# A graph-attention layer on one core: the one-hot of a group's destinations, built at the head of VectorE's step instead of after the carries

## The chip, the core and the metric

The program runs on one core of a Trainium2 chip. The core's engines work side by side, each through its own list of instructions: TensorE (PE, with PEld for its weight loads), VectorE (DVE), ScalarE (ACT), GpSimd (POOL) and SyncE (SP), which here only issues transfers. They meet by semaphores: an instruction adds to one when it is done, another waits until it has reached a number. The metric is the device time of one execution in microseconds (us), the median of some runs.

## The reference

Two graph layers with a normalisation behind each. Layer 0, which the change touches, is attention over edges (4 heads of 32), on 12,500 nodes of 128 features and 200,000 edges sorted by destination, with every node joined to itself as well:

```python
xl = (x @ W_l).reshape(N, HEADS, C)
xr = (x @ W_r).reshape(N, HEADS, C)
h = xl[src] + xr[dst]
e = jnp.einsum('ehc,hc->eh', jax.nn.leaky_relu(h, NEG_SLOPE), att)
emax = jax.ops.segment_max(e, dst, num_segments=N)
p = jnp.exp(e - emax[dst])
denom = jax.ops.segment_sum(p, dst, num_segments=N)
alpha = p / denom[dst]
msg = alpha[:, :, None] * xl[src]
out = jax.ops.segment_sum(msg, dst, num_segments=N).reshape(N, HID) + bias
```

Then the input is added and the sum normalised. Layer 1 sums gathered node features and edge features by destination and passes the sums through two matrix products. Everything is float32.

## The kernel before

The edges are cut into 196 groups of 1024, each laid out as 8 tiles of 128 edges. Layer 0 is one sweep over the groups (some 114 to 3017 us of the span), unrolled by four; layer 1 is a second sweep. As the edges are sorted, a group's destinations lie in a window of 128 nodes (further windows, where they don't, are looped over). So "fetch the row of my destination" and "sum by destination" are products with one-hot matrices: `node_of` (nodes by edges) and `edge_of` (edges by nodes).

The sweep is a pipeline written out by hand. Each engine has a `step(g, near)`, and in step g it works on several groups at once, in a fixed order:

- **DVE**: `maxima(g)` adds the logits when PE's products are there (L1178) and scans the maxima along the runs of equal destinations (L1180, L1182); `further_one_hots(g + 1)` ends with the small L1154; `carry(g - 1)` adds what the last window passes on to the first message (L1201, L1204); `across(g)` scans the maxima across the partitions (L1210 to L1214) and signals `carry_ready`; `first_of(g + 2)` (L1134); `edge_one_hot(g - 1)` takes the destinations relative to the window (L1220, signals `dst_taken0`), waits for that instruction's own end, and builds the one-hot (L1223, signals `edge_of_made`); `prepare(g + 1)` makes the penalties (L1164, signals `src_taken0`, to L1169); `shift(g)` waits for `carry_back` and subtracts the maxima (L1244 to L1253); a piece of the merge, a side job in four phases that normalises finished rows; `weigh(g)` multiplies the gathered rows by the weights (L1190, signals `rows_free0`, so the gather buffer is free again); another piece of the merge.
- **PE**: `sources(g + 1)` (L790, waits for the gathered rows); two transposes of the maxima (L893, L894); `targets(g + 1)` (L799, with `node_of`); two transposes back (L899, L900, wait for `carry_ready`, signal `carry_back`); in one phase the merge's products (L599); `sum_up(g - 1)` (L841, waits for `edge_of_made`, then L831, L832); `attend(g + 1)` (L825, signals `products_ready`, for which L1178 waits); `pick_last(g - 1)` (L863); in one phase the merge's residual (L599).
- **ACT**: relu (L968), the distance of each destination from the window's nodes (L1023), the exponentials (L1005 to L1007), the copy of the sums and their way out (L982, L989), and the one-hot `node_of` (L1030).
- **SP**: its step for group s issues `load_group(s)`: `dst_near` (L686), `dst_row` (L688, 513 KB), then the window's rows of `xr_table` (L724), then `load_sources(s + 1)`: `src_idx` (L695). L686 waits for `dst_taken0` and so, through the ring of four buffers, for L1220 of DVE's step s - 3; L695 waits in the same way for `src_taken0`, for L1164 of DVE's step s - 3. In one step of four, three loads of the merge (L565) come ahead of L686, behind a wait for PE.
- **POOL**: for each group 8 gathers of 128 rows (L757), after a wait for that group's `src_idx` and one for `rows_free0` of the group four before it. Nothing else.

The one-hot's two instructions and the semaphore between them:

```python
v.tensor_tensor(dst_rel[:, 0:n_of], dst_near[s][:, 1:n_of + 1], ...,
                ALU.subtract).then_inc(S("dst_taken0"), 1)
wait_alone(v, v_waits, S("dst_taken0"), g.times(1, U + 1))
```

Of the kernel before, what the change touches and what calls it, by code (L numbers as in the profile page):

```python
# [140 lines left out]
def further_windows(eng, n, span, body):  # L141

    eng.reg_mov(n, 1)
    with eng.While(lambda: eng.snap(n) <= eng.snap(span[1])):
        body()
        eng.reg_add(n, n, 1)


def wait_alone(eng, waits, sem, value):


    eng.wait_ge(sem, value)
    eng.sem_inc(waits, 1)
# [20 lines left out]
def build(nc, a, out, edges, groups, blocks):  # L174
# [8 lines left out]
    def tiles(g):  # L183

        return tiles_of_last if g.j is None and g.c == groups - 1 else T

    ctx = ExitStack()
    with ctx:
# [77 lines left out]
        def in_tiles(t, n=T):  # L266

            return t[:, 0:n * P].rearrange("n (t p) -> n p t", t=n)
# [22 lines left out]
        def S(name):  # L291
            if name not in sems:
                sems[name] = nc.alloc_semaphore(name)
            return sems[name]
# [275 lines left out]
        def merge_phase(g):  # L570

            return 0 if not g.at_least(1) else (g.c - 1) % U + 1
# [125 lines left out]
        with nc.Block() as block:  # L698
# [386 lines left out]
            def _(v):  # L1085
# [44 lines left out]
                def first_of(g):  # L1130

                    s = g.c % U
                    v.wait_ge(S(f"row_in0{s}"), g.use(16, 16))
                    v.tensor_tensor(first_node[:, s:s + 1], node_id[:, 0:1], firsts[:, bass.ds(g.times(1), 1)], ALU.add)\  # L1134
                     .then_inc(S("first_made"), 1)

                def further_one_hots(g, span):

                    s = g.c % U
                    first, to = first_node[:, s:s + 1], tiles(g) * P  # L1140
                    ids = dst_row[s][:, 1:1 + to].rearrange("n (p t) -> n p t", t=tiles(g))

                    def further():
                        v.reg_add(n_hide, n_hide, 1)
                        wait_alone(v, v_waits, S("node_of_made"), g.times(1, 1))
                        wait_alone(v, v_waits, S("node_more_used"), count(n_hide))
                        v.tensor_scalar(first, first, float(P), None, ALU.add).then_inc(S("more_chain"), 1)
                        v.wait_ge(S("more_chain"), count(n_hide))
                        v.tensor_scalar(in_tiles(node_more, tiles(g)), ids, first, None, ALU.is_equal).then_inc(S("node_more_made"), 1)
                        wait_alone(v, v_waits, S("node_more_made"), count(n_hide))  # L1150

                    wait_alone(v, v_waits, S("first_made"), g.times(1, 1))
                    further_windows(v, n, span, further)
                    v.tensor_tensor(last_node[:, s:s + 1], first, dst_row[s][:, to:to + 1], ALU.is_equal)  # L1154
# [5 lines left out]
                def prepare(g):  # L1160

                    big, n = dst_big[g.c % 2], tiles(g)
                    v.wait_ge(S("big_made"), g.times(1, 1))
                    v.tensor_tensor(by_head(pens_of(g), n)[:, :, 1:n], big[:, 1:n].unsqueeze(1).to_broadcast([P, H, n - 1]),  # L1164
                                    big[:, 2:n + 1].unsqueeze(1).to_broadcast([P, H, n - 1]), ALU.subtract)\
                     .then_inc(S("src_taken0"), 1)
                    v.tensor_scalar(pen_first[g.c % 2][:, 0:n], big[:, 1:n + 1], big[:, 0:1], -1.0, ALU.subtract, ALU.mult)
                    v.tensor_scalar(pen_last[g.c % 2][:, 0:n], big[:, 1:n + 1], big[:, n + 1:n + 2], None, ALU.subtract)
                    v.tensor_tensor(is_last[g.c % 2][:, 0:n], big[:, 1:n + 1], big[:, 2:n + 2], ALU.not_equal)\  # L1169
                     .then_inc(S("pens_made"), 1)  # L1170

                def maxima(g):

                    soft.at(g.times(SOFT_LINKS))
                    v.wait_ge(S("products_ready"), g.times(1, 1))
                    pens, n = pens_of(g), tiles(g)
                    linear = rows[g.c % U][:, 0:n, D:DW].rearrange("p t h -> p h t")
                    v.tensor_tensor(by_head(logit, n), by_head(products, n), linear, ALU.add).then_inc(S("logits_made"), 1)  # L1178
                    v.wait_ge(S("logits_made"), g.times(1, 1))
                    soft.link(v.tensor_tensor_scan(fwd[:, 0:H * n], pens[:, 0:H * n], logit[:, 0:H * n], -BIG,  # L1180
                                                   ALU.add, ALU.max))
                    v.tensor_tensor_scan(run[:, 0:H * n][:, ::-1], pens[:, :0:-1], fwd[:, 0:H * n][:, ::-1], -BIG,  # L1182
                                         ALU.add, ALU.max).then_inc(S("run_ready"), 1)
# [33 lines left out]
                def edge_one_hot(g, span):  # L1217

                    s, n_of = g.c % U, tiles(g)
                    v.tensor_tensor(dst_rel[:, 0:n_of], dst_near[s][:, 1:n_of + 1], firsts[:, bass.ds(g.times(1), 1)].to_broadcast([P, n_of]),  # L1220
                                    ALU.subtract).then_inc(S("dst_taken0"), 1)
                    wait_alone(v, v_waits, S("dst_taken0"), g.times(1, U + 1))
                    one_hot = lambda k: v.tensor_tensor(edge_of[k][:, 0:n_of, :], dst_rel[:, 0:n_of].unsqueeze(2).to_broadcast([P, n_of, P]),  # L1223
                                                        near_row.unsqueeze(1).to_broadcast([P, n_of, P]), ALU.is_equal)

                    def further():
                        v.reg_add(n_sum, n_sum, 1)
                        wait_alone(v, v_waits, S("edge_more_used"), count(n_sum))
                        one_hot(1).then_inc(S("edge_more_made"), 1)
                        wait_alone(v, v_waits, S("edge_more_made"), count(n_sum))  # L1230
                        v.tensor_scalar(dst_rel[:, 0:n_of], dst_rel[:, 0:n_of], -float(P), None, ALU.add)\
                         .then_inc(S("rel_chain"), 1)
                        wait_alone(v, v_waits, S("rel_chain"), count(n_sum))

                    further_windows(v, n, span, further)
                    one_hot(0).then_inc(S("edge_of_made"), 1)
# [55 lines left out]
                def step(g, near):  # L1292
                    last = g + -1
                    more = not (g.j is None and g.c >= groups)
                    if not g.at_least(1):
                        prepare(g)
                        first_of(g)
                        homes_of_merges()
                        first_of(g + 1)
                        starts_of_steps()  # L1300
                        further_one_hots(g, near(g))
                    if more:
                        maxima(g)
                    if not (g.j is None and g.c + 1 >= groups):
                        further_one_hots(g + 1, near(g + 1))
                    if g.at_least(1):
                        carry(last)
                    if more:
                        across(g)
                    if not (g.j is None and g.c + 2 >= groups):  # L1310
                        first_of(g + 2)
                    if g.at_least(1):
                        edge_one_hot(last, near(last))
                    if not (g.j is None and g.c + 1 >= groups):
                        prepare(g + 1)
                    if more:
                        shift(g)
                    phase, m = merge_phase(g), merge_of(g)
                    if phase == 1:
                        merge_in(m, 0, 1)  # L1320
                    if phase == 2:
                        merge_stats(m, 0, "m_a")
                    if phase == 3:
                        merge_gamma(m, 0)
                        clear_neighbours(m)
                    if phase == 4:
                        merge_stats(m, 0, "m_b")
                    if more:
                        weigh(g)
                    if phase == 1:  # L1330
                        merge_weigh(m, 0, 1)
                    if phase == 2:
                        merge_root(m, 0, 1, "m_a")
                    if phase == 4:
                        merge_root(m, 0, 1, "m_b")
# [503 lines left out]
```

## Time and profile before

| | |
|---|---|
| median of 3 runs | 5601.17 us (5585.71 to 5614.44) |
| the profiled execution, its own time | 5592.59 us |
| its span | 5590.8 us |
| PE busy | 3380.3 us, 60% of the span |
| PEld busy | 2783.1 us, 50% |
| DVE busy | 2123.4 us, 38% |
| ACT busy | 1581.1 us, 28% |
| POOL busy | 2993.1 us, 54% |
| mean granted clock of TensorE, share of full speed | 0.782 |

The durations come from the profiled execution; 1.8 us of its time lie outside its span. An engine counts as busy while an instruction of it runs; issuing a transfer isn't counted, but POOL's gathers are. In a timeline the bracket at the end of a line tells how long the engine was idle before it and what the profile takes for the event that ended the wait; "issue" means that nothing is seen to have been waited for, "remote" that the releaser isn't seen.

### The profile page before, as it was taken

Reading aid. Unit: us, or ns where it says so; the run is one execution under the profiler, and the core shown is the slowest. Engines: PE = TensorE matmul, PEld = TensorE weight load, DVE = VectorE, ACT = ScalarE, POOL = GpSimd, SP = SyncE. Lnnn points to the kernel's source line nnn. Section 1 sums busy time; section 2 is a strip of 40 time slices with the busy share of each in tenths; the row PEclk is TensorE's granted clock in tenths of the full one; section 3 lists DMA queues with packets and bytes.
Section 4 is the critical chain, followed back from the end, with each engine's and each line's share of the span. In section 5 each row is a group of like instructions: output and inputs, shape, how many; then the busy total and the mean of one; then the engine's idle time right before and its main releaser. Section 6 shows DMA issues by size and latency. Waiting matters only on the chain. (4 is left out here: it accounts for less than half of the span.)

```text
span 5590.8 us, 80598 instructions
## 1 busy us (share of the span) xinstructions
PE 3380.3 (60%) x19219; PEld 2783.1 (50%) x19220; DVE 2123.4 (38%) x8183; ACT 1581.1 (28%) x3438; POOL 2993.1 (54%) x3200
## 2 busy tenths in 40 slices
PE   7677766667676766766765555555455555555455
PEld 5555544445454544545543454545454545545455
DVE  5555545445455545545545222222222222222222
ACT  4334433334343433433432111111111111111111
POOL 3555554545545544545542655555565565555554
PEclk8877878778777888888777777777777777777777
DMA  6333333333333333333333333333333333333332
GB/s 192 91 89 95 92 85 92 88 84 98 89 90 90 93 87 89 91 85 94 93 89 64 99 90 92 92 92 93 90 94 91 93 93 92 93 92 93 89 92 76
DMA packets 446503, 518.20 MB, mean 93 GB/s; under 512 B 198373, under 2 KB 346536, under 8 KB 446472
## 3 DMA queue, kind: packets, MB, share of 16 engines
q1 hardware_dynamic: 272374, 268.22, 16.5%
q0 software_dynamic: 100032, 208.27, 15.2%
q10 hardware_dynamic: 74066, 41.37, 2.5%
q8 instruction: 12, 0.20, 0.0%
q14 instruction: 19, 0.16, 0.0%
HBM read 470.23 MB, written 47.29 MB: 93 GB/s over the span
## 5 line engine op out<-in xcount | busy, mean ns | idle before, releaser
L757 POOL DMA_INDIRECT rows<-xl_table,src_idx x1563 | 1489.3, 953 | 1421.1 <-DVE wmsg L1190 602.9
L1542 POOL DMA_INDIRECT rows<-x_table,src_idx x1563 | 1486.3, 951 | 1087.5 <-issue 601.5
L1595 PE MATMUL ph<-ident,relu_h 128*128 128x128 f32 x196 | 84.0, 429 | 1114.2 <-DVE relu_h L1742 731.7
L1595 PEld LDWEIGHTS ph<-ident,relu_h 128*128 128x128 f32 x196 | 33.2, 169 | 1165.2 <-DVE relu_h L1742 754.1
L799 PE MATMUL ph<-node_of,xr_win 128*128 128x512 f32 (+1 forms) x782 | 512.1, 791 | 8.8 <-issue 7.9
L841 PE MATMUL pA<-wmsg,edge_of 128*128 128x136 f32 x3126 | 422.9, 290 | 85.6 <-issue 52.5
L863 PE MATMUL pA<-win,last_node 128*1 128x136 f32 x392 | 97.5, 340 | 620.1 <-ACT win L982 510.9
L1636 ACT ACTIVATE relu_h<-ph,b 128x128 f32<-128x128 f32 x196 | 71.9, 367 | 1365.6 <-PE ph L1600 917.8
L968 ACT ACTIVATE relu_h<-ph 128x512 f32<-128x512 f32 x391 | 231.9, 596 | 784.2 <-PE ph L799 504.8
L841 PEld LDWEIGHTS pA<-wmsg,edge_of 128*128 128x128 f32 x3126 | 395.0, 197 | 95.2 <-issue 91.6
L825 PE MATMUL pT<-att_heads,relu_h 128*128 128x48 f32 x3126 | 381.7, 272 | 66.9 <-issue 64.4
L1023 ACT ACTIVATE node_of<-dst_row,first_node 128x1024 f32<-128x1024 int32 x196 | 405.3, 2068 | 3.2 <-DVE first_node L1134 2.5
L825 PEld LDWEIGHTS pT<-att_heads,relu_h 128*128 128x128 f32 x3126 | 374.5, 195 | 55.7 <-issue 47.8
L790 PE MATMUL ph<-ident,rows 128*128 128x128 f32 x1563 | 315.9, 369 | 54.8 <-issue 53.8
L863 PEld LDWEIGHTS pA<-win,last_node 128*1 128x1 f32 x392 | 20.9, 80 | 658.6 <-issue 655.9
L1178 DVE TENSOR_TENSOR logits<-pT,rows 128x32 f32<-128x32 f32 x196 | 39.5, 201 | 733.5 <-remote 647.4
L790 PEld LDWEIGHTS ph<-ident,rows 128*128 128x128 f32 x1563 | 258.7, 192 | 118.1 <-issue 113.4
L1564 PE MATMUL pT<-node_of,dst_row 128*128 128x128 f32 x1558 | 299.8, 374 | 0.0
L1564 PEld LDWEIGHTS pT<-node_of,dst_row 128*128 128x128 f32 x1558 | 295.8, 292 | 0.5
L1737 DVE TENSOR_TENSOR xr<-xr,pA 128x128 f32 x98 | 28.3, 289 | 681.1 <-DMA dst_row<-in_dst 675.0
L1564 PE MATMUL pA<-edge_of,dst_row 128*128 128x128 f32 x1568 | 285.9, 359 | 0.6 <-issue 0.4
L799 PEld LDWEIGHTS ph<-node_of,xr_win 128*128 128x128 f32 x782 | 189.8, 269 | 189.8 <-issue 177.2
(197 smaller groups left out, 6296.2 us busy)
## 6 DMA issues: line engine op xcount, KB each, us to landing
dst_row<-in_dst SPq DMA_DIRECT2D x195, 513.0 KB
dst_row<-in_edge_attr SPq DMA_DIRECT2D x195, 512.0 KB
rows<-xl_table,src_idx POOLq DMA_INDIRECT x1563
rows<-x_table,src_idx POOLq DMA_INDIRECT x1563
sums_table<-win ACTq DMA_DIRECT2D x196, 68.0 KB
xr_win<-xr_table SPq DMA_DIRECT2D x196, 64.0 KB
relu_h<-x_table SPq DMA_DIRECT2D x196, 64.0 KB
out_x<-relu_h ACTq DMA_DIRECT2D x196, 64.0 KB
```

Source lines behind the costliest of these rows:

```text
L757: pool.indirect_dma_start(rows[s][:, t, 0:DW], None, xl_table[:, :], bass.IndirectOffsetOnAxis(ap=src_idx[s][:, t:t + 1], axis=0))\
L790: pe.matmul(h[:, t, :], rows[s][:, t, 0:D], ident[:, :], start=(t % 4 == 0), stop=False, is_transpose=True)
L799: return [pe.matmul(h[:, k:min(k + 4, tiles(g)), :], xr_of[:, :], by_tile[:, k:min(k + 4, tiles(g)), :], start=False, stop=stop) for k in ...
L825: ins = pe.matmul(out_t[:, t, :], relu_h[0][:, t, :], att_heads[:, :], start=(t == 0), stop=(t == tiles(g) - 1))
L841: ins = pe.matmul(pA[k][:, 0:WC], edge_of[k][:, t, :], w[:, t, :], start=(t == 0), stop=(t == tiles(g) - 1))
L863: pe.matmul(pick, last_node[:, g.c % U:g.c % U + 1], win[:, :], start=True, stop=True)\
L968: act.activation(relu_h[0][:, k:to, :], ph[0][:, k:to, :], ACT.Relu, scale=1.0 - GAT_SLOPE)\
L1023: act.activation(in_tiles(node_of[g.c % 2], tiles(g)), ids, ACT.Abs, scale=-1.0, bias=first_node[:, s:s + 1])\
L1542: pool.indirect_dma_start(rows[s][:, t, 0:D], None, x1_table[:, :], bass.IndirectOffsetOnAxis(ap=src_idx[s][:, t:t + 1], axis=0))\
L1564: ins = pe.matmul(bank, m[:, t, :], one_hot[:, t, :], start=(k == 0 and t == 0), stop=(k == 1 and t == n - 1))
L1595: pe.transpose(across_bank, x1_slot[s], ident[:, :]).then_inc(S("x1_across"), 1)
L1636: act.activation(of, z_bank, ACT.Identity, bias=b1[:, 0:1])
```

## The change

DVE's step calls `edge_one_hot(last, ...)`, where `last` is group g - 1, right after `further_one_hots` and ahead of `carry(last)` and `across(g)`, instead of behind `first_of(g + 2)`. For the last two groups it stays where it was. No instruction is added or taken away, and the other engines' lists are the same.

```diff
--- before.py
+++ after.py
@@ -1303,13 +1303,16 @@
                         maxima(g)
                     if not (g.j is None and g.c + 1 >= groups):
                         further_one_hots(g + 1, near(g + 1))
+                    one_hot_first = g.j is not None or 1 <= g.c < groups - 1
+                    if one_hot_first:
+                        edge_one_hot(last, near(last))
                     if g.at_least(1):
                         carry(last)
                     if more:
                         across(g)
                     if not (g.j is None and g.c + 2 >= groups):
                         first_of(g + 2)
-                    if g.at_least(1):
+                    if g.at_least(1) and not one_hot_first:
                         edge_one_hot(last, near(last))
                     if not (g.j is None and g.c + 1 >= groups):
                         prepare(g + 1)
```

## Rows read from the trace of the kernel before

**Rows 1.** Windows, layer 0's sweep: PE, PEld, DVE, ACT, POOL busy, clock, DMA share, GB/s

```profile
114.00:3017.00 2903.00, 1976.14 (x10787) 1456.13 (x10786) 1471.80 (x6135) 1132.38 (x2381) 1468.88 (x1542) 0.80 0.34 89
```

**Rows 2.** L1178 by itself, whole span: least/median/most ns, first and last start

```profile
L1178 DVE TENSOR_TENSOR logits<-pT,rows x196: 161/202/209, 114.6 to 3016.9; 128x32 f32<-128x32 f32 x195, 128x12 f32<-128x12 f32 x1
```

**Rows 3.** Timeline of DVE, 1537 to 1610: start, duration, form [idle before <-releaser]

```profile
1538.60 0.20 DVE L1178 TENSOR_TENSOR logits<-pT,rows 128x32 f32<-128x32 f32 x1 [13.81 <-remote]
...
1548.20 0.20 DVE L1178 TENSOR_TENSOR logits<-pT,rows 128x32 f32<-128x32 f32 x1 [0.29 <-PE pT L825]
...
1560.90 0.20 DVE L1178 TENSOR_TENSOR logits<-pT,rows 128x32 f32<-128x32 f32 x1 [1.34 <-remote]
...
1574.38 0.20 DVE L1178 TENSOR_TENSOR logits<-pT,rows 128x32 f32<-128x32 f32 x1 [0.36 <-remote]
...
1599.29 0.20 DVE L1178 TENSOR_TENSOR logits<-pT,rows 128x32 f32<-128x32 f32 x1 [12.86 <-remote]
```

**Rows 4.** Timeline of POOL, 1522 to 1604, same columns

```profile
1548.72 0.95 POOL L757 DMA_INDIRECT rows<-xl_table,src_idx  x1 [12.51 <-DVE wmsg L1190]
...
1557.52 0.95 POOL L757 DMA_INDIRECT rows<-xl_table,src_idx  x1 [0.30 <-issue]
1562.59 0.95 POOL L757 DMA_INDIRECT rows<-xl_table,src_idx  x1 [4.12 <-DMA src_idx<-in_src]
...
1576.52 0.95 POOL L757 DMA_INDIRECT rows<-xl_table,src_idx  x1 [4.20 <-DMA src_idx<-in_src]
...
1595.36 0.95 POOL L757 DMA_INDIRECT rows<-xl_table,src_idx  x1 [0.30 <-issue]
```

**Rows 5.** Timeline of PE, 1560 to 1600

```profile
1587.82 0.20 PE L825 MATMUL pT<-att_heads,relu_h 128*128 128x48 f32 x1 [1.18 <-issue]
```

**Rows 6.** Waits, 700 to 2900: total us, times, longest

```profile
DVE logits L1178 <- remote: 517.1, 56, 16.5
...
POOL rows L757 <- DVE wmsg L1190: 482.6, 44, 14.5
...
POOL rows L757 <- DMA src_idx<-in_src: 244.0, 67, 4.6
...
PE pA L841 <- DVE edge_of L1223: 23.2, 26, 1.6
```

**Rows 7.** Waits of SP's queue, 700 to 2900

```profile
SPq L686 <- DVE dst_rel L1220: 565.6, 73, 21.5
```

**Rows 8.** Timeline of SP, 1537 to 1584

```profile
1566.19 0.33 SPq L686 DMA_DIRECT2D dst_near<-in_dst  x1
...
1573.98 0.27 SPq L695 DMA_DIRECT2D src_idx<-in_src  x1
1578.97 0.33 SPq L686 DMA_DIRECT2D dst_near<-in_dst  x1
...
1582.10 0.01 SPq L695 DMA_DIRECT2D src_idx<-in_src  x1
```

**Rows 9.** Timeline of DVE, the step of 1538.60

```profile
1539.64 0.28 DVE L1201 TENSOR_TENSOR carried<-pA,r_exp 1x132 f32<-1x132 f32 x1
...
1541.20 0.14 DVE L1210 COPY carry_f<-carry_f 4x1 f32<-4x1 f32 x1 [0.97 <-PE pT L894]
...
1542.14 0.15 DVE L1220 TENSOR_TENSOR dst_rel<-dst_near,firsts 128x8 f32<-128x8 int32 x1
...
1543.91 0.18 DVE L1164 TENSOR_TENSOR step_pen<-dst_big 128x28 f32<-128x28 f32 x1
...
1544.36 0.18 DVE L1244 TENSOR_TENSOR from_f<-pT,pen_first 128x32 f32<-128x32 f32 x1
```

**Rows 10.** Timeline of PE, 1538 to 1549

```profile
1543.81 0.20 PE L900 MATMUL pT<-ident,carry_b 4*128 4x4 f32 x1
```

**Rows 11.** Timeline of ACT, 1538.5 to 1549

```profile
1544.33 2.09 ACT L1023 ACTIVATE node_of<-dst_row,first_node 128x1024 f32<-128x1024 int32 x1
```

**Rows 12.** Lines of DVE, 700 to 2900: busy, mean ns | idle before, releasers

```profile
L1210 DVE COPY carry_f<-carry_f 4x1 f32<-4x1 f32 x147 | 20.6, 140 | 170.8 <-PE pT L894 110.8 <-issue 34.3 <-remote 25.5
```

## The prediction

> **What bounds the kernel now.** I read the busy table first, then the windows of each layer, the list of waits of a long middle stretch of layer 0, and last the timelines of DVE, POOL, SP, PE and ACT over five steps. The edit touches layer 0 only. There no engine is full: in 2903 us PE is busy 1976, DVE 1472, POOL 1469 [rows 1]. So the length of a step is set by a chain, and the reader is to see which one. Call t0 the moment at which DVE adds the logits (L1178), the first work of its step. Over 195 steps a step takes (3016.9-114.6)/195 = 14.88 us [rows 2], but no step looks like that: the four steps that I follow take 9.60, 12.70, 13.48 and 24.91 us [rows 3]. What separates them is POOL. Its gathers (L757) come 1.26 us apart, 8 to a group.
>
> Step 1538.60, short: no gather starts until 1548.72 [rows 4]. Steps 1548.20 and 1560.90, middle: one group is gathered, for instance from 1548.72 to 1557.52 + 0.95 = 1558.47, and DVE goes on at 1560.90, 2.43 later. Step 1574.38, long: POOL begins at 1576.52 and runs two groups without a break, the last gather from 1595.36 to 1596.31. PE's last product, the one that L1178 waits for, starts at 1587.82 [rows 5], yet L1178 starts at 1599.29, some 11 us after it and 2.98 after the last gather. So while POOL gathers without a pause, what PE signals reaches DVE late, near the end of the run. That is how I read the 517.1 us in which L1178 waits for "remote" [rows 6]: the trace names no releaser there because PE is long done. The Trainium skill, "Perfetto Trace Analysis", section "Tensor Engine Instruction (MATMUL, LD_WEIGHTS)", says that the end shown for a matmul is computed, and that the update pushed when PSUM has acknowledged the writes, and its spreading, lie outside the profiled window; a lag of this kind can hide there, though no row shows what it consists of.
>
> **What decides whether a run doubles.** A group's gathers need its list of sources (src_idx, L695 on SP) and a free buffer (weigh, L1190). In the stretch of 147 steps [rows 12] POOL waits 44 times for L1190 and 67 times for src_idx [rows 6]; the other 36 groups join the run before. The three counts reproduce the stretch: 44 x 9.60 + 67 x 13.09 + 36 x 24.91 = 2196 of 2200 us (13.09 is the mean of the two middle steps). And src_idx is late for a reason that sits on SP. SP issues dst_near, dst_row, the window and then src_idx in program order, and dst_near waits for L1220, in 73 of the steps as the last thing, 565.6 us in all [rows 7]. In the middle step of 1560.90 the run begins at 1562.59 and ends 9.75 later, 1572.34; dst_near goes at 1566.19, 3.60 us after the run began, and src_idx at 1573.98, behind its end [rows 8]. In the long step dst_near goes at 1578.97, 2.45 after the run's start, and src_idx only 3.13 later, at 1582.10, well inside the run. So SP is slowed from a few us into a run until its end: src_idx either gets out early and its group joins the run, or comes after it. About 1 us decides between 13 and 25 us.
>
> **The change part by part.**
> 1. Work. L1220 and L1223 are the same two instructions on the same data; nothing is added. From L1220 to L1164 is 1.77 us [rows 9], and this block goes ahead of L1201, L1210 and the rest.
> 2. What is pushed back on DVE. L1201 goes 1.77 later; nobody reads its result before PE's sums, which come behind carry_ready. L1210 idles 0.97 ahead of 1541.20 for PE's transposes, so it comes at 1541.20 - 0.97 + 1.77 = 1542.00, 0.80 later. Carry_ready is then 0.80 later too, near 1542.9, and what waits for it (L899, just ahead of L900) stands in PE's order behind products that run to 1543.8; L900 starts at 1543.81 [rows 10]. Price 0, hidden by the products L799; if that cover went, 0.80 a step.
> 3. What comes forward on DVE. L1164 follows L1210 by the L1210-L1220 distance of 0.94, so 1542.94 for 1543.91. L1244 must await L900 (1543.81 + 0.20), so at most 0.35 is won, and the exponentials behind it queue on ACT after L1023, which runs from 1544.33 to 1546.42 [rows 11]. Gain 0.
> 4. PE no longer waits for the one-hot (L841, 23.2 us in 147 steps [rows 6]): at best -23.2 x 195/147 = -31 us. In long and middle steps PE then waits longer elsewhere, so I count 0 there and keep -31 as a bound.
> 5. DVE's gap ahead of L1210, 170.8 us in 147 steps [rows 12], is filled by the block. Were all of it on the path: -170.8 x 195/147 = -227. By points 2 and 3 it isn't.
> 6. SP. L1220 moves from t0 + 3.54 to about where L1201 stands, t0 + 1.04: SP's dst_near, dst_row and window go 2.5 us earlier, in all but one step of four (where three loads of the merge stand ahead of them in SP's order, and part of the gain is lost). No instruction is queued past another on SP, and none on POOL. src_idx is released by L1164 at t0 + 4.34 instead of t0 + 5.31. This is the term that no first look at DVE shows.
>
> **The sum.** In a step whose run starts 0.5 us after t0, dst_near would go some 0.7 us after the run's start (3.60 in the middle step, 2.45 in the one that doubled). SP is then through its first three loads before it is slowed, and src_idx goes at about t0 + 4.75 and lands inside the run of 9.75 us. So nearly every middle step turns into a long one. A long run fetches two groups, the step after it finds POOL idle, and steps alternate short, long. From rows 3 and 4: short, from 1538.60 to the run's start, 1548.72, is 10.12; long, from the run's start 1576.52 to 1599.29, is 22.77; together 32.89 for two groups, 16.45 each against 14.97 now. The steps with the merge's loads ahead of dst_near could stay single, but in the alternation they fall into the short place after a while; I leave one step in ten, 15 of 147, single. 15 x 13.09 + 66 x 32.89 = 2367 us against 2200: +167, times 195/147 is +222 us. Against the profiled execution's own 5592.59 us this is **5815 us**; the median of the runs is 8.6 higher, less than the spread of the three runs, and I leave it out. With half of the middle steps (33) left the sum gives +107 x 1.327 = +142, 5735; with none left 73.5 x 32.89 = 2417, +289, 5882. These bound the likeliest case.
>
> **The rivals.**
> (a) Slower by another road, chance 0.13. PE's carry_back (L900, t0 + 5.2) falls later into a run that starts at t0 + 0.5, and is held like L825. Then weigh waits for the run's end, and no run can double. A step is 0.52 (1548.20 to 1548.72) + 9.75 (eight gathers) + 2.04 (from 1572.34, a run's end, to 1574.38) + 3.84 (L1244 to the next L1178, 1544.36 to 1548.20) = 16.15; 147 x 16.15 = 2374, +174, times 195/147 +231: 5824. For it: L825 is held in the same way. Against it: in both middle steps DVE got past L1244 in time, else their 13 us could not be.
> (b) No change, chance 0.15. The mixture of steps stays as it is, as src_idx hangs on L1164, whose release moves by 0.97 only, and just PE's wait for the one-hot goes: -31, about 5562. The Trainium skill, "Perfetto Trace Analysis", section "Optimization Strategy", gives the rule behind the edit: find the gaps of the busiest engine, find which instruction ends them, and let that one start sooner. PE is the busiest engine and the one-hot ends 26 of its gaps; by this rule the 31 us are the gain. Row and rule agree on the gap, and by the rule the sum would be -31 and by mine +222.
> (c) The other side, faster, chance 0.13. SP is slowed already when dst_near is released, since the runs begin before t0 once steps are even, and src_idx lands a pause behind every run. Then all steps are single: 147 x 13.09 = 1924, -276, times 195/147 -366: 5227. It decides from the point at which src_idx lands later than one gather spacing (1.26 us) behind the last gather. For it: the middle step is the commonest now, 67 of 147. Against it: an earlier release can't make SP later by itself.
> (d) DVE's gap is on the path after all (point 5): 5366, chance 0.07.
> That the change doesn't do what it says is excluded by its condition: it holds for 194 of the 196 groups, all but the last two.
>
> **How the numbers follow.** My forecast has 0.52, with (a) slower is 0.65. A measurement here can tell some 0.5%, 28 us: (b) lies at its edge and I count it as no change, 0.15; (c) and (d) faster, 0.20. The range reaches from 5555 (b, a little beyond) to 5890 (nothing single left), and holds the forecast, (a) and (b), 0.80. The own range of the likeliest case is 5735 to 5882.
>
> **What would show it.** Of POOL's waits in the same stretch, those for src_idx should fall from 67 to about 15 and those for L1190 rise from 44 to about 66; steps should alternate near 10 and 23 us; dst_near should stand near t0 + 1.2, src_idx inside the run; L1178's wait for "remote" should grow from 517 us; the gap ahead of L1210 should all but vanish, and L841's wait for the one-hot with it; layer 1 should not move. Wrong: src_idx still the common wait (b, c), steps near 16 with no doubled run (a), or a shorter stretch with the same mixture (d).

## The result and the profile after

The changed kernel takes 5656.73 us, the kernel before 5601.58 (medians of 22 runs each): a ratio of 1.0097, 95% interval 1.0075 to 1.0119. So it is slower by 1.0%, 55 us, where the forecast had 4.0%, 222 us. The profiled execution's span is 5649.7 us, 58.9 more than before, and the growth lies in layer 0. Its sweep, L1178 by itself:

```profile
L1178 DVE TENSOR_TENSOR logits<-pT,rows x196: 171/202/208, 114.9 to 3079.1; 128x32 f32<-128x32 f32 x195, 128x12 f32<-128x12 f32 x1
```

From first to last that is 2964.2 us where it was 2902.3 [rows 2], 61.9 more: 15.20 a step for 14.88. TensorE's granted clock in the sweep is 0.81, for 0.80 before [rows 1], so it is not the clock. The waits of the stretch from 700 to 2900 us (total, times, longest):

```profile
POOL rows L757 <- DVE wmsg L1190: 711.6, 91, 15.6
DVE logits L1178 <- remote: 544.7, 50, 16.2
...
PE pT L899 <- DVE carry_b L1214: 90.9, 71, 5.9
...
DVE sums L653 <- remote: 66.6, 16, 4.8
...
DVE from_f L1244 <- remote: 52.6, 17, 6.1
...
POOL rows L757 <- DMA src_idx<-in_src: 31.6, 11, 4.3
```

Against [rows 6] the reader is to see three things. POOL's wait for src_idx went from 67 times to 11, near the forecast, but its wait for weigh (L1190) rose from 44 to 91, much more than the short steps explain. L841's wait for the one-hot is gone from the list, and in its place L899 waits 90.9 us for the carries, where the same list of before has:

```profile
PE pT L899 <- DVE carry_b L1214: 7.1, 3, 3.6
```

And on DVE two waits without a releaser have grown, at L653 from 16.7 us and at L1244 from 10.5, both for something that PE made.

Two steps show how this hangs together. The timeline of DVE in the changed kernel (start, duration, form, idle before):

```profile
2224.52 0.20 DVE L1178 TENSOR_TENSOR logits<-pT,rows 128x32 f32<-128x32 f32 x1 [1.37 <-issue]
...
2225.70 0.17 DVE L1220 TENSOR_TENSOR dst_rel<-dst_near,firsts 128x8 f32<-128x8 int32 x1
...
2228.02 0.13 DVE L1210 COPY carry_f<-carry_f 4x1 f32<-4x1 f32 x1
...
2233.34 1.21 DVE L1190 TENSOR_TENSOR wmsg<-rows,pT 128x1024 f32<-128x1024 f32 x1
...
2236.42 0.20 DVE L1178 TENSOR_TENSOR logits<-pT,rows 128x32 f32<-128x32 f32 x1
...
2246.85 0.50 DVE L653 BATCH_NORM_STATS2 sums<-ph 128x6 f32<-128x128 f32 x2 [4.34 <-remote]
...
2247.86 1.21 DVE L1190 TENSOR_TENSOR wmsg<-rows,pT 128x1024 f32<-128x1024 f32 x1
...
2249.66 0.20 DVE L1178 TENSOR_TENSOR logits<-pT,rows 128x32 f32<-128x32 f32 x1
```

The timelines of POOL and then of SP in the same steps:

```profile
2223.29 0.95 POOL L757 DMA_INDIRECT rows<-xl_table,src_idx  x1 [15.57 <-DVE wmsg L1190]
...
2232.07 0.95 POOL L757 DMA_INDIRECT rows<-xl_table,src_idx  x1 [0.30 <-issue]
2235.45 0.95 POOL L757 DMA_INDIRECT rows<-xl_table,src_idx  x1 [2.43 <-DVE wmsg L1190]
...
2244.26 0.95 POOL L757 DMA_INDIRECT rows<-xl_table,src_idx  x1 [0.30 <-issue]
2249.88 0.95 POOL L757 DMA_INDIRECT rows<-xl_table,src_idx  x1 [4.67 <-DVE wmsg L1190]
```

```profile
2225.89 0.33 SPq L686 DMA_DIRECT2D dst_near<-in_dst  x1
...
2233.17 0.03 SPq L695 DMA_DIRECT2D src_idx<-in_src  x1
2237.94 0.33 SPq L686 DMA_DIRECT2D dst_near<-in_dst  x1
...
2242.51 0.01 SPq L695 DMA_DIRECT2D src_idx<-in_src  x1
```

And that of PE:

```profile
2229.11 0.19 PE L899 MATMUL pT<-ident,carry_f 4*128 4x4 f32 x1 [1.20 <-DVE carry_b L1214]
...
2242.21 1.02 PE L599 MATMUL ph<-sums,ident 128*128 128x256 f32 x4
```

The block stands where the change puts it: L1220 at t0 + 1.18, dst_near (L686) at t0 + 1.37. In the first step the run began at 2223.29, 1.23 ahead of t0, so dst_near goes 2.60 into it, and src_idx goes at 2233.17, just behind its end (2232.07 + 0.95 = 2233.02). The earlier release didn't bring it into the run. In the second step src_idx goes at 2242.51, well ahead of the run's end at 2244.26 + 0.95 = 2245.21. Still the run doesn't double: the next gather starts 4.67 us later and waits for L1190. For the run began at 2235.45, 0.97 **ahead** of t0 = 2236.42, right behind the weigh of the step before (2233.34 + 1.21 = 2234.55). L653 then stands for PE's L599, whose products end at 2243.23; DVE moves 3.62 later, 1.64 behind the run's end; weigh is queued behind it and is over at 2249.07, and only then are there gathers again. In the first step the carries alone do something: L1210 now comes 3.50 us after L1178 with no idle time before it, so L899 waits 1.20 us. A step of before in the same place of the four, also with a run that started ahead of it, has L1210 at 1.65, and without idle time too:

```profile
2284.80 0.20 DVE L1178 TENSOR_TENSOR logits<-pT,rows 128x32 f32<-128x32 f32 x1 [1.34 <-issue]
...
2286.45 0.14 DVE L1210 COPY carry_f<-carry_f 4x1 f32<-4x1 f32 x1
```

To count this over the sweep I sorted DVE's steps 8 to 189 by POOL: short, the last run was over within 5 us of t0; doubled, the next group's gathers follow the run within 1.7 us; single, the rest. Counts and mean lengths, worked out from the timelines:

```
              short        single       doubled     a single run starts    weigh ends
before     42 x 10.67   95 x 12.98   45 x 22.75     t0 + 0.34              run's end + 0.38
after      46 x 11.49   86 x 13.10   50 x 22.28     t0 - 0.91              run's end + 2.46
```

The sums are 2705 and 2769 us, 64 more in 182 steps: nine single steps gave way to four short and five doubled ones (4 x 10.67 + 5 x 22.75 - 9 x 12.98 = +40), short steps are 0.82 longer (+38), single ones 0.12 longer (+10) and doubled ones 0.47 shorter (-23). In the steps that aren't short src_idx was issued inside the run in 35 of 140 before and in 87 of 136 after. All the other 49 after the change are single steps: in the median single step dst_near still goes 2.60 us into the run (3.64 before), as the run itself starts earlier. Weigh ended behind the run in 48 of the 95 single steps of before, and in 76 of the 86 after.

The short steps were hardly slowed, they moved. The steps go in fours, as the merge's phases do. Before, 31 of the 45 doubled steps are in phase 2 and 27 of the 42 short ones in phase 3, at 10.20; after, 29 of 50 doubled are in phase 3 and 29 of 46 short ones in phase 4, at 11.82, where the 14 short ones of before took 11.56.

### The profile page after: what moved, and what is told of

It is laid out like the page before. It is cut to its first block and busy times, and to the rows that moved or that the text cites. A ratio compares the mean times of both kernels' runs of the same rounds, so it can differ in the third digit from the quotient of the medians.

```text
span 5649.7 us, 80598 instructions
## 1 busy us (share of the span) xinstructions
PE 3353.0 (59%) x19219; PEld 2753.3 (49%) x19220; DVE 2128.1 (38%) x8183; ACT 1577.5 (28%) x3438; POOL 2998.7 (53%) x3200
## 5 line engine op out<-in xcount | busy, mean ns | idle before, releaser
L799 PE MATMUL ph<-node_of,xr_win 128*128 128x512 f32 (+1 forms) x782 | 478.2, 744 | 16.9 <-issue 13.3
L841 PE MATMUL pA<-wmsg,edge_of 128*128 128x136 f32 x3126 | 435.6, 296 | 34.8 <-issue 32.2
L841 PEld LDWEIGHTS pA<-wmsg,edge_of 128*128 128x128 f32 x3126 | 406.9, 202 | 44.4 <-issue 40.3
L1178 DVE TENSOR_TENSOR logits<-pT,rows 128x32 f32<-128x32 f32 x196 | 39.5, 201 | 786.4 <-remote 713.9
L790 PE MATMUL ph<-ident,rows 128*128 128x128 f32 x1563 | 286.2, 343 | 47.9 <-issue 47.1
L790 PEld LDWEIGHTS ph<-ident,rows 128*128 128x128 f32 x1563 | 236.5, 179 | 106.0 <-issue 100.8
L1567 PEld LDWEIGHTS pA<-edge_of,dst_row 128*128 128x128 f32 x1568 | 275.3, 272 | 5.2 <-issue 3.4
```

What stands on the lines that cost most here:

```text
L790: pe.matmul(h[:, t, :], rows[s][:, t, 0:D], ident[:, :], start=(t % 4 == 0), stop=False, is_transpose=True)
L799: return [pe.matmul(h[:, k:min(k + 4, tiles(g)), :], xr_of[:, :], by_tile[:, k:min(k + 4, tiles(g)), :], start=False, stop=stop) for k in ...
L841: ins = pe.matmul(pA[k][:, 0:WC], edge_of[k][:, t, :], w[:, t, :], start=(t == 0), stop=(t == tiles(g) - 1))
L1567: ins = pe.matmul(bank, m[:, t, :], one_hot[:, t, :], start=(k == 0 and t == 0), stop=(k == 1 and t == n - 1))
```

## The experiments

Each ratio is to the kernel before on the same chip, with its 95% interval. The chips differ (before took 5689 us on one, 5602 on another), so the ratios are compared, not the times.

**The release alone, and the order with a late release.** e1 moves only L1220 (`relative`):

```diff
+                    if g.at_least(1):
+                        relative(last)
                     if g.at_least(1):
                         carry(last)
```

> Only the subtraction L1220, whose end releases SP's dst_near, goes to the head of DVE's step; the one-hot L1223 stays behind the carries. Theory now held: the early release does make src_idx come in time and runs of gathers double, and what kept that from the changed kernel is that its carries come 1.8 us later, so that weigh, not src_idx, is late. Then this kernel doubles more runs than the change (over 60 of 182 steps; 45 before, 50 after the change) and is slower than it: 5680 to 5815 us. Rival 1 (the forecast on record: the release is everything, the later carries cost nothing): 5815. Rival 2 (the release does nothing, the later carries are the whole loss): as before, 5600 within 28.

5788.35 for 5689.01: ratio 1.0172 (1.0127 to 1.0216). Slower than the change, as expected, but not by the road expected: 43 steps double, not over 60, fewer than in before (50 short at 12.46, 89 single at 13.6, 43 doubled at 23.59). Src_idx is inside the run in 77 of 132. So each kind of step is longer than in the trace of before (which is from a chip 1.6% faster), and no run here splits that up. One cause can be seen, a signal held by a run that started early. A step of e1, DVE and then PE (L1248 is L1244 there):

```profile
1851.56 0.20 DVE L1178 TENSOR_TENSOR logits<-pT,rows 128x32 f32<-128x32 f32 x1 [0.91 <-PE pT L825]
...
1860.14 0.19 DVE L1248 TENSOR_TENSOR from_f<-pT,pen_first 128x32 f32<-128x32 f32 x1 [4.32 <-remote]
```

```profile
1854.99 0.20 PE L900 MATMUL pT<-ident,carry_b 4*128 4x4 f32 x1
```

PE's transpose back is over at 1855.19, and DVE gets to know it 4.95 us later. So the release alone costs all that the change costs and more, and rival 2, that it does nothing, falls.

e2 keeps the changed order, but SP waits for L1134:

```diff
-            sp.wait_ge(S("dst_taken0"), g.times(1, 1))
+            if g.at_least(1):
+                sp.wait_ge(S("first_made"), g.times(1, 0))
```

> The change as it is, but SP's dst_near waits for L1134, behind the carries, about where it was released before. Theory now held: POOL waits for src_idx again in some 60 of 147 steps of the stretch from 700 to 2900 us (67 before, 11 after the change), and the later carries cost what they cost by themselves, 0 to 0.6 us a step: 5600 to 5700. Rival 1: the time of before, 5600 within 28. Rival 2: the time of the change, 5657 within 28.

Ratio 0.9948 (0.9918 to 0.9978), a little **faster** than before. I had expected no gain; rival 1, the time of before within 28 us, just holds, as the medians lie 21 us apart. dst_near goes at t0 + 4.52 in the median step, later than before (4.11) and than in the change (1.46), and 36 steps double for 45. With the order of the change and a late release the whole loss is gone, so it comes with the time of the release. e15 tries that on the unchanged order:

```diff
-            sp.wait_ge(S("dst_taken0"), g.times(1, 1))
+            sp.wait_ge(S("src_taken0"), g.times(1, 3))
```

> The kernel before with its order unchanged, but SP's dst_near waits for L1164 instead of L1220, 1.8 us later in DVE's step. If the time of SP's release sets how many runs double, fewer do now (under 40 of 182, 45 before), more steps wait for src_idx (over 100 of 182 single runs), and the kernel is 0.5 to 2% faster than before. If DVE's order set the loss of the change and the gain of the late release with it, this one takes the time of before, within 0.5%.

Ratio 0.9902 (0.9864 to 0.9939), which leaves out the four longest of its twelve runs; with all twelve the medians are 5608.94 and 5648.54, a ratio of 0.993. 32 doubled steps, 118 single, 32 short, in the execution of 5628.39 us that was profiled. Its waits of the stretch:

```profile
POOL rows L757 <- DMA src_idx<-in_src: 663.6, 116, 13.3
...
POOL rows L757 <- DVE wmsg L1190: 52.1, 7, 13.0
```

With the one-hot and the carries in their old order, a later release makes the kernel 0.7 to 1.0% faster, and an earlier one (e1) 1.7% slower.

**The order with POOL nearly idle.** e5 and e6 are the kernels before and after with one gather for a group instead of eight, from the fifth group on.

> The kernel before with one gather for a group of layer 0 instead of eight, from the fifth group on; the other seven tiles of a buffer keep old rows, so this part of the work is left out. It shows the step with POOL nearly idle. All theories: no wait of some us without a releaser at L1178, steps near 10 us, so about 5600 - 195 x 4.8 = 4660 us.

> The changed kernel with one gather for a group of layer 0 instead of eight, from the fifth group on; the other seven tiles of a buffer keep old rows, so this part of the work is left out. Against the same cut of the kernel before it gives the price of the order on DVE without POOL's runs. Theory now held: L899 waits for carry_ready, and a step takes 0.3 to 1.2 us more, so 60 to 230 us more in all. Rival 1 (later carries are hidden by L799): the same time within 28 us. The gap filled (case d of the forecast): 100 to 230 us less.

4671.69 and 4763.55 us (ratios 0.8198, 0.816 to 0.8235, and 0.8361, 0.8323 to 0.84): the order by itself costs 91.9 us, 0.47 a step, within what was expected. PE's lines from 500 to 1900 us, before's cut and then after's (L845 is L841 there, L903 is L899):

```profile
L845 PE MATMUL pA<-wmsg,edge_of 128*128 128x136 f32 x2288 | 296.4, 283 | 95.5 <-DVE edge_of L1227 95.5
...
L903 PE MATMUL pT<-ident,carry_f 4*128 4x4 f32 x143 | 31.5, 220 | 0.0
```

```profile
L845 PE MATMUL pA<-wmsg,edge_of 128*128 128x136 f32 x2176 | 307.7, 299 | 39.9 <-issue 39.9
...
L903 PE MATMUL pT<-ident,carry_f 4*128 4x4 f32 x136 | 26.5, 195 | 123.8 <-DVE carry_b L1218 123.8
```

The wait for the one-hot, 95.5 us in 143 steps, is replaced by a wait for the carries, 123.8 in 136, and 39.9 ahead of the sums: 1.20 a step for 0.67. So DVE's later carries aren't hidden by the products L799.

**A gate on POOL.** e3 (before) and e4 (after) let the gathers of group c start only when L1178 of step c - 3 is done:

```diff
+                        wait_alone(pool, pool_waits, S("logits_made"), j * U + (s -2))
                         gather(s, T)
```

> The kernel before, but POOL starts the gathers of group c only when DVE has begun step c - 3 (one more wait on L1178's semaphore, from the fifth group on), so a run can't be longer than 8. If runs of 16 are what makes a step long, every step now takes about 13 (the single runs of before and after: 12.3 to 13.8), so 14.9 - 13 = 1.9 less in 195 steps: about 370 us, 6 to 7%, below the kernel before on the same chip. If the length of a run doesn't matter, and POOL's gathers are late because they start late, it is slower than before.

> The changed kernel with the same gate. Theory now held (in the changed kernel a run starts at the end of weigh, ahead of DVE's step, and so ends ahead of the next weigh, which takes the place of src_idx as what comes late): the gate puts the start behind L1178, weigh at about 9 comes inside the run again, and a step takes 12.3 to 13: at or below the gated kernel before, 5200 to 5350 on a chip where before takes 5600. Rival (the later carries are the loss by themselves): 0.5 us a step, some 90 us, above the gated kernel before.

Ratios 0.9527 (0.9483 to 0.9571) and 0.9493 (0.9461 to 0.9525): both faster than both kernels, 5336 and 5322 us where before takes 5602, and doubled runs are gone but for two in e3. The steps are 13.6 and 13.5 on the mean, a little over the 13 or less that was expected, so e3 gains 4.7% and not 6 to 7%. The two orders can't be told apart, so the rival of a loss of 90 us by the carries falls. Steps of e4, L1178 (L1184 there) and POOL:

```profile
1539.93 0.20 DVE L1184 TENSOR_TENSOR logits<-pT,rows 128x32 f32<-128x32 f32 x1 [1.37 <-issue]
...
1552.63 0.20 DVE L1184 TENSOR_TENSOR logits<-pT,rows 128x32 f32<-128x32 f32 x1 [1.70 <-remote]
...
1565.33 0.20 DVE L1184 TENSOR_TENSOR logits<-pT,rows 128x32 f32<-128x32 f32 x1 [1.00 <-PE pT L831]
```

```profile
1540.94 0.95 POOL L757 DMA_INDIRECT rows<-xl_table,src_idx  x1 [6.10 <-DVE logits L1184]
...
1549.72 0.95 POOL L757 DMA_INDIRECT rows<-xl_table,src_idx  x1 [0.30 <-issue]
1553.64 0.95 POOL L757 DMA_INDIRECT rows<-xl_table,src_idx  x1 [2.98 <-DVE logits L1184]
```

A step of 12.70 is the run's start, 1.01 behind t0, a run of 9.73 and 1.96 till L1178 moves on. Weigh ends 0.27 ahead of the run's end on the mean of all steps of e4, where it is 2.46 behind it in the single steps of the changed kernel.

e11 puts the gate on every second group only (`if s % 2 == 0`), so that a run starts behind t0 and the next group may join it. That is the forecast's picture made by force.

> The changed kernel, with POOL's gate (start only when DVE has begun step c - 3) on every second group only. The other groups may join the run before them. Theory now held: the forecast went wrong at one place, it took a run to start behind t0; in the changed kernel it starts at the end of weigh, 1.2 ahead of t0, and weigh then comes behind its end. Here every second run starts 1.0 behind t0, so weigh (9 to 10) falls inside it (end 10.75) and the second group joins it in most pairs: over 60 doubled runs of 182 steps (50 in the change), each followed by a short step, 16 us a group and 5700 to 5850, 2 to 4% above the kernel before. Rival (something else keeps runs single in the changed kernel): fewer doubled runs than in the change, and about 13.5 a step as with the gate on every group, 5% below the kernel before.

Ratio 1.0989 (1.0956 to 1.1022), 6204.93 us. All 182 steps alternate, 91 short at 11.72, 91 doubled at 24.11:

```profile
1998.74 0.20 DVE L1186 TENSOR_TENSOR logits<-pT,rows 128x32 f32<-128x32 f32 x1 [1.37 <-issue]
...
2022.63 0.20 DVE L1186 TENSOR_TENSOR logits<-pT,rows 128x32 f32<-128x32 f32 x1 [9.23 <-remote]
...
2035.19 0.20 DVE L1186 TENSOR_TENSOR logits<-pT,rows 128x32 f32<-128x32 f32 x1 [0.90 <-PE pT L833]
...
2060.42 0.20 DVE L1186 TENSOR_TENSOR logits<-pT,rows 128x32 f32<-128x32 f32 x1 [17.20 <-remote]
...
2071.68 0.21 DVE L1186 TENSOR_TENSOR logits<-pT,rows 128x32 f32<-128x32 f32 x1 [1.37 <-issue]
```

The mechanism was under-priced in the expectation (16 a group; it is 17.9): both kinds of step are longer than in the kernel before, by 1.05 and 1.36. Why was not tested.

e12 and e16 shift the gate: to PE's `products_ready` (a run starts at t0 + 0.26 on the mean, for 1.02 in e4), and to the end of L1182 (1.55).

> The changed kernel with the gate on every group, but on PE's signal that the products are there (the one L1178 waits for) instead of L1178's own end: the run starts some 0.5 us earlier in the step. If a step is the run and what comes behind it (12.65 = 1.0 + 9.75 + 1.9 in the common step of the gated kernels), every such step is 0.5 shorter, some 70 to 100 us below the gate at L1178 (5230 to 5260 on a chip where that takes 5322); but if weigh now falls behind the run's end in more steps, as theory has it for early runs, this is eaten up again, step for step some 1.3 us.

> The changed kernel with the gate on every group at L1182's end, 0.5 us later than at L1178. If the step is the start of the run, 9.75 and 1.9 behind it, each is 0.5 longer than with the gate at L1178, 100 us, 5400 to 5430 where that takes 5322 and before takes 5600 (ratio 0.965 to 0.97). If a later start saves as much in steps in which weigh comes late (73 of 182 there), the ratio is 0.945 to 0.96.

Ratios 0.9575 (0.9545 to 0.9604) and 0.9598 (0.955 to 0.9646). The earlier start is eaten up as feared: 95 of 182 steps have weigh behind the run by over 0.5 us (73 in e4) and take 14.42, the other 87 take 12.80. The later start pays in its ordinary steps (13.62 for 12.99) and gets part of it back in the others (63 at 13.88 for 73 at 14.30). L1178 is the best of the three places tried.

**Weigh out of L653's shadow.** e7 moves `merge_stats` of phase 2 behind `weigh`, and e13 does so together with the gate of e4.

> The changed kernel, with weigh ahead of the merge's first statistics (L653) in the steps of phase 2, where DVE stands at L653 for PE's L599 while POOL gathers. Theory now held: in these steps weigh then ends inside the run, and nearly all of them double (more than 35 of 45, against 14 after the change); the time stays within 1.5% of the changed kernel, since a doubled run is given back by a short step. Rival (the wait at L653 costs its 67 us of 2200): some 90 us faster than the changed kernel, and no more doubled runs than there.

> The changed kernel with the gate at L1178 on every group, and weigh ahead of the merge's statistics in phase 2. The gated kernels have steps in which weigh ends behind the run (59 of 182 in before, 73 after the change), at 14.3 instead of 13.0. If phase 2 is where they come from, some 20 of them go and the time falls by about 30 us; if they come from the late start of the other phases, nothing changes.

e7: ratio 1.0134 (1.0094 to 1.0174), against 1.0097 of the change. Of the 45 steps of phase 2 only 2 stay single (25 in the change), but 28 double, not over 35; the other 15 are short. So the wait at L653 is what keeps most of these steps single, and taking it away buys nothing: the time is that of the change within the intervals. That a doubled run takes back what the wait cost fits this, but is not shown apart. e13: 0.9702 (0.9669 to 0.9735), 2% slower than e4, where I expected nothing or a little gain. The steps with a late weigh fall from 73 to 33, but the others rise from 12.99 to 13.58 and the late ones to 15.63. Why is open.

**What is split and what is thinned.** e9 has a second gate in the middle of a group (gathers 5 to 8 wait for L1253).

> The changed kernel with the gate, and a second one in the middle of a group: gathers 5 to 8 wait for L1253 of that step. No run is longer than 4 gathers, 5 us. If signals are held only from some 4 to 6 us into a run, nothing is held now, and a step is as long as with POOL idle or as the two halves with the way to L1253 need: 10.5 to 12 us, 560 to 860 us less than before. If the signals are held by POOL's being busy at all, steps stay near 13.

Ratio 0.9569 (0.9532 to 0.9606): faster than before, but no better than one gate; steps of 13.65. The expectation of 10.5 to 12 failed. In 95 of 182 steps the halves of neighbouring groups join, so runs of 8 form again, which the expectation had excluded. But the 87 steps touched only by runs of 4 take 12.73 too, and in them L1178 comes 3.48 us after the end of PE's last product for it and 1.14 after the last gather (medians). So four gathers and a pause don't free the signals.

e14 fetches a quarter of each row by as many instructions.

> The kernel before, but from the fifth group on a gather of layer 0 fetches a quarter of each row (132 bytes instead of 528) by the same number of instructions; the rest of a buffer keeps old rows, so this part of the work is left out. If signals are held by POOL's making the transfers (its instructions come 1.26 us apart whatever they carry), the steps stay as in the kernel before, at 14 to 15 us with runs of 16 among them. If the bytes in flight hold them, L1178's waits without a releaser go and steps near 10 to 11 us are left, some 800 us less.

5628.87 us, a single run, beside 5636.9 for the kernel before. Over the stretch from 700 to 2900 us the windows show 64 GB/s for the 90 of before, and the sweep is as long as ever (L1188 is L1178 there):

```profile
700.00:2900.00 2200.00, 1529.57 (x8260) 1133.32 (x8258) 1124.36 (x4684) 871.17 (x1821) 1139.95 (x1196) 0.82 0.28 64
```

```profile
L1188 DVE TENSOR_TENSOR logits<-pT,rows x196: 170/203/210, 114.4 to 3005.9; 128x32 f32<-128x32 f32 x195, 128x12 f32<-128x12 f32 x1
```

2891.5 us in 195 steps, 14.83 each. So three quarters of the gathered bytes don't show in the time, where leaving out seven of eight gathers did (e5). The mixture isn't quite the same: 33 steps double for 45, and L1178's waits without a releaser are 382.8 us for 517.1. The Trainium skill, "Perfetto Trace Analysis", section "DMA Instruction — SWDGE (GPSIMD)", says that the time shown for such an instruction is the making of its descriptors, not the moving of data; 953 ns a gather with 132 bytes a row and with 528 agree with that.

## Why the prediction was wrong, point by point

- **What bounds the kernel, and what decides whether a run doubles**: borne out in the main. Gating POOL's runs takes 5% off either kernel (e3, e4), forcing doubled runs adds 10% (e11), and the time of SP's release moves the time in both directions (e1, e2, e15). What holds the signals is not shown; e14 excludes most of the bytes. That three counts and four steps gave 2196 of 2200 us was in part luck: the stretch has 35 short steps at 10.74, 76 single ones at 13.03 and 36 doubled ones at 22.86, where the sum had 44 at 9.60, 67 at 13.09 and 36 at 24.91.
- **Point 6**, the release: right for dst_near, which goes at t0 + 1.46 in the median step. That src_idx then falls inside the run was right in 87 of 136 steps only. POOL's waits for it went from 67 to 11 (about 15 forecast), but partly by luck: in 49 steps src_idx was late as before, and in 31 of these POOL waited for weigh, which was later still.
- **Point 2**, price 0 for the later carries, hidden by L799: wrong. The 0.80 was about right: the mean place of L1210 goes from t0 + 2.86 to t0 + 3.84. But in steps like the two shown, where it hadn't been idle, it comes 1.85 later, and L799 doesn't hide it: L899 waits 90.9 us in 144 steps, 0.63 each; with POOL nearly idle the order costs 0.47 a step. With the gathers running little of it is seen in the total: e2 is no slower than before, and e4 no slower than e3.
- **Point 4**, PE's wait for the one-hot: it went, all 23.2 us, and L899's wait took its place. The rule of the Trainium skill, "Perfetto Trace Analysis", section "Optimization Strategy", that rival (b) weighed holds for the gap that was closed; the trace shows the next gap, 83.8 us more, opened by the same edit.
- **The sum** holds the step that failed: "In a step whose run starts 0.5 us after t0, dst_near would go some 0.7 us after the run's start" and "So nearly every middle step turns into a long one." Single runs don't start there after the change. They start 0.91 **ahead** of t0 on the mean, and 68 of the 86 wait for weigh and nothing later. Two things follow. dst_near goes 2.60 us into the run in the median single step, not 0.7, so in 49 of 86 src_idx still goes out behind the run. And the run ends ahead of the next weigh in 76 of 86 (2.46 on the mean of all); in the steps shown it is L899, L1244 (in e1) or L653 that comes late in weigh's chain, and the last two stand for what PE had done long before, in that same run; over all steps this is not counted. So only 5 more of 182 steps double, where the forecast had 66 of 147 for 36. I had taken weigh to come in time because it did in the steps that I read; in the kernel before it already ended behind the run in 48 of 95 single steps. Where a run starts behind t0 with src_idx in time, it does double: all 91 in e11, at 1.01 behind.
- **The direction** was right in part by the mechanism forecast (five more doubled steps, +40 us of 64), and in part not: the +38 of the short steps comes in the main from their lying in another phase.
- **The rivals**: (a) named weigh behind the run, but let the run start behind t0, priced a step at 16.15 where it is 13.1, and had no run double where 50 do. (c) named runs that begin before t0 and src_idx behind them; that is so in part of the single steps, but not in all steps, and the kernel wasn't faster. (b) and (d) did not occur: the mixture changed only a little, but the time rose by 55 us.

## What to carry to other kernels

A signal that is given earlier also starts what waits for it earlier; price the start of that work (here POOL's next run) and everything it collides with, not only the engine whose instruction moved. When one of two conditions of a start is brought forward, write down when the other one will come under the new start, not under the old one. Here the fix was the opposite of hurrying: a wait that puts POOL's run at a fixed place in the step takes 5% off, and between the two orders on DVE no difference is then seen.

## What was not expected of the hardware

- Signals between engines come late while POOL issues gathers without a pause. PE's L900 was over 4.95 us before DVE's L1244 moved (e1), and DVE's L653 moved 3.62 us after the end of PE's L599, 1.64 behind the run's end (after). With one gather for a group (e5) no wait of L1178 in the stretch from 500 to 1900 us is longer than 1.3 us. A quarter of the bytes leaves the sweep as long (e14); a pause after four gathers doesn't end the holding (e9). What does hold the signals stays open.
- The same kernel before took 5602, 5637, 5649 and 5689 us (medians) on four chips, 1.6% apart, more than the change is worth.
